# Straight-line code, a DMA transpose in the last stage, and K and Q projections from rounded parts

### What is the reference?

```python
# x: (128, 64, 128) float32, ctx the same; 16 heads of 8
x = x + tanh(g_xattn[0]) * attn(layernorm(x), ctx, ctx, ...)       # 16 heads, softmax
x = x + tanh(g_ffn[0])   * moe(layernorm(x), ...)                  # 4 experts, 128 -> 256 -> 128
x = x + tanh(g_xattn[1]) * attn(layernorm(x), ctx, ctx, mask, ...) # masked
x = x + tanh(g_ffn[1])   * ffn(layernorm(x), ...)

def attn(query, key, value, Wq, bq, Wk, bk, ...):
    q = query @ Wq.T + bq
    k = key @ Wk.T + bk
    ...

def ffn(x, w1, conv_w, conv_b, w2):
    h = bit_linear(x, w1)                    # rows of x rounded to integers of -128..127
    h = depthwise_conv1d(h, conv_w, conv_b)  # 512 channels, 3 taps along the sequence
    h = silu(h)
    return bit_linear(h, w2)                 # rows of h rounded to integers, w2 ternary

def act_quant(x):
    scale = 127.0 / clip(max(abs(x), axis=-1), 1e-05)
    return clip(round(x * scale), -128, 127) / scale
```

### What does the change do?

All loops are written out as straight code. In the last stage the four transposes of TensorE and the copy from PSUM are gone: ScalarE now makes the integers (`integers`), and a DMA issued by SyncE transposes them from `q2b` to `q2t` in SBUF; the small scale `sc_l` moves from ScalarE to VectorE. The layer norm of that stage takes three steps on GpSimd in place of four. In both attention stages K and Q of most groups are the sum of three products of rounded parts (high and low of the weights and of the input); the low parts come from GpSimd, the high part of the context too, and that of the normalised input from ScalarE. The parts lie in buffers of other stages.

```diff
@@ -217,14 +216,13 @@
             for t in range(first, last + 1):
                 step(t, t % mod, lambda k: 0 <= t + k < T)
 
-        def run_tiles(eng, step, lead, lag, lo=2, T=T, first=None, before=(), body=2, mod=2):
+        def run_tiles(eng, step, lead, lag, lo=2, T=T, first=None, before=(), mod=2):
 
 
 
 
 
             before = dict(before)
-            n = (T - lead - lo) // body
 
             def straight(first, end):
                 for t in range(first, end):
@@ -233,16 +231,11 @@
                     step(t, t % mod, lambda k: 0 <= t + k < T)
 
             straight(-lead if first is None else first, lo)
-            if lo in before:
-                before[lo]()
-            with eng.Fori(0, n) as i:
-                for k in range(body):
-                    step(i * body + (lo + k), (lo + k) % mod, lambda k: True)
-            straight(lo + body * n, T + lag)
-
-
-
-        TILES8 = dict(body=8, mod=8, lo=8)
+            straight(lo, T + lag)
...
-        LN_STEPS = 4
+        LN_STEPS = 3
 
         def ln_rstd(pool, t, par):
-
-            m = LN_STEPS * t
-
-            def step(out, a, b, op):
-                pool.tensor_tensor(out, a, b, op).then_inc(s["ln_ready"], 1)
 
             wait(pool, "ln_mv", t + 1)
             wait(pool, "xn_ready", t - 1)
-            step(ln_ve[:, par, :], ln_mv[:, par, 1:2], const[:, C_EPS:C_EPS + 1], ALU.add)
-            step(ln_nm[:, par, :], ln_mv[:, par, 0:1], const[:, C_NEG:C_NEG + 1], ALU.mult)
-            wait(pool, "ln_ready", m + 2)
-            step(ln_rs[:, par, :], ln_ve[:, par, :], const[:, C_POW:C_POW + 1], ALU.pow)
-            wait(pool, "ln_ready", m + 3)
-            step(ln_nr[:, par, :], ln_nm[:, par, :], ln_rs[:, par, :], ALU.mult)
+            pool.tensor_tensor(ln_ve[:, par, :], ln_mv[:, par, 1:2], const[:, C_EPS:C_EPS + 1], ALU.add)\
+                .then_inc(s["ln_ready"], 1)
+            wait(pool, "ln_ready", LN_STEPS * t + 1)
+            pool.tensor_tensor(ln_rs[:, par, :], ln_ve[:, par, :], const[:, C_POW:C_POW + 1], ALU.pow)\
+                .then_inc(s["ln_ready"], 1)
+            wait(pool, "ln_ready", LN_STEPS * t + 2)
+            pool.tensor_scalar(ln_nr[:, par, :], ln_mv[:, par, 0:1], ln_rs[:, par, :], -1.0, ALU.mult, ALU.mult)\
...
+        ctx_hi, ctx_lo = mx_hi[:, 0, :], mx_lo[:, 0, :]
+        xn_hi, xn_lo = mx_hi[:, 1, :], mx_lo[:, 1, :]
+        w_hi = f_wk_hi[:, TAPS - 1, 0:2 * P].rearrange("p (w d) -> p w d", w=2)
+        w_lo = f_wk_lo[:, TAPS - 1, 0:2 * P].rearrange("p (w d) -> p w d", w=2)
...
-            def store(t, par, has):
-                wait(sp, "x_out", t + 1)
-                sp.dma_start(out[bass.ds(t, 1)].rearrange("o p d -> p (o d)"), x_tile(t)).then_inc(stored, 16)
-
-            run_tiles(sp, store, 0, 0)
+            def ffn(t, par, has):
+                if has(0):
+
+                    in_registers(sp, t + 1, t - 1)
+                    sp.wait_ge(s["const_in"], 16)
+                    wait(sp, "q2_int", t + 1)
+                    wait(sp, "out_mm", t - 1)
+                    sp.dma_start_transpose(q2t[:, par, :].rearrange("p (c n) -> p c n", c=FC), q2b[:, par, :])\
+                        .then_inc(q2t_in[par], 16)
+                if has(-2):
+                    wait(sp, "x_out", t - 1)
+                    sp.dma_start(out[bass.ds(t - 2, 1)].rearrange("o p d -> p (o d)"), x_tile(t - 2)).then_inc(stored, 16)
+
+            lead_in(ffn, 0, T + 1)
...
+            def split_ctx(L, n, gp):
+                in_registers(pool, n, parts_done(L, n))
+                pool.wait_ge(s["const_in"], 16)
+                pool.wait_ge(ctx_ld[gp], group_loads(n, gp))
+                wait(pool, "k_mm", n)
+                pool.tensor_scalar(ctx_hi, ctx_t[:, gp, :], const[:, C_ONE:C_ONE + 1], 0.0, ALU.mult, ALU.add)\
+                    .then_inc(s["ctx_hi_done"], G)
+                wait(pool, "ctx_hi_done", parts_done(L, n))
+                pool.tensor_tensor(ctx_lo, ctx_t[:, gp, :], ctx_hi, ALU.subtract).then_inc(s["ctx_lo_done"], G)
+
+            def split_xn(L, n):
+                in_registers(pool, n + G, n, parts_done(L, n))
+                pool.wait_ge(s["const_in"], 16)
+                wait(pool, "xn_copied", n + G)
+                wait(pool, "q_mm", n)
+                pool.tensor_tensor(xn_lo, xn_t[:], xn_hi, ALU.subtract).then_inc(s["xn_lo_done"], G)
+
...
+                    if j == 1 and has(3) and not whole(t, 1):
+                        split_xn(L, n + 3)
...
+                    if j == 2 and has(6) and not whole(t, -2):
+                        split_ctx(L, n + 6, gpar)
...
-            def copy_xn(src):
+            def split_qk_weights(L):
+                act.wait_ge(s["w0_in" if L == 0 else "w1_in"], 16)
+                act.activation(w_hi, w_t[:, L, 0:2, :], ACT.Copy).then_inc(s["w_hi_done"], 1)
+
+            def copy_xn(src, parts=False):
+                if parts:
+                    act.activation(xn_hi, src, ACT.Copy)
                 act.activation(xn_t[:], src, ACT.Copy).then_inc(s["xn_copied"], G)
...
-            def late_scale(t, par):
-                wait(act, "sc_v", t + 5)
-                wait(act, "x_out", t - 1)
-                act.activation(sc_l[:, par:par + 1], sc_i[:, 1 - par, 1:2], ACT.Copy, scale=f_s[:, 6:7])\
-                    .then_inc(s["sc_late"], 1)
+            def integers(t, par):
+
+                wait(act, "q2_ready", t + 1)
+                if not isinstance(t, int) or t >= 2:
+                    act.wait_ge(q2t_in[par], q2t_loads(t - 2, par))
+                act.activation(q2b[:, par, :], q2[:, par, :], ACT.Identity, bias=const[:, C_NRND:C_NRND + 1])\
+                    .then_inc(s["q2_int"], 1)
 
             def ffn(t, par, has):
                 if has(-1):
                     silu(t - 1, 1 - par)
                 if has(2):
                     quantise(t + 2, par)
-                if has(-4):
-                    wait(act, "q2_tr", t - 3)
-                    wait(act, "out_mm", t - 5)
-                    act.activation(q2t[:, par, :], bank[PT], ACT.Copy).then_inc(s["q2_copied"], 1)
-                if has(-3):
-                    late_scale(t - 3, 1 - par)
                 if has(4):
 
                     ln_apply(act, t + 4, par, "q1_done", t + 3)
+                if has(-2):
+                    integers(t - 2, par)
                 if has(2):
                     copy_xq(t + 2, par)
...
-                if has(-3):
-
-                    wait(dve, "q2_ready", t - 2)
-                    wait(dve, "q2_tr", t - 4)
-                    dve.tensor_scalar(q2b[:, o, :], q2[:, o, :], ROUND, 127.0, ALU.subtract, ALU.min)\
-                        .then_inc(s["q2_int"], 1)
                 if has(-5):
                     wait(dve, "out_mm", t - 4)
                     wait(dve, "sc_late", t - 4)
                     dve.scalar_tensor_tensor(out=x_tile(t - 5), in0=bank[6][:, 0:P], scalar=sc_l[:, o:o + 1],
                                              in1=x_tile(t - 5), op0=ALU.mult, op1=ALU.add).then_inc(s["x_out"], 1)
+                if has(-3):
+                    wait(dve, "x_out", t - 4)
+                    dve.tensor_scalar(sc_l[:, o:o + 1], sc_i[:, par, 1:2], f_s[:, 6:7], None, ALU.mult)\
+                        .then_inc(s["sc_late"], 1)
...
+            def project_parts(w, hi, lo, name):
+                pe.matmul(bank[FRONT], w_hi[:, w, :], hi, start=True, stop=False)
+                pe.matmul(bank[FRONT], w_hi[:, w, :], lo, start=False, stop=False)
+                pe.matmul(bank[FRONT], w_lo[:, w, :], hi, start=False, stop=True).then_inc(s[name], G)
...
                     if j == 0 and has(4):
-                        pe.wait_ge(ctx_ld[1 - gpar], group_loads(n + 4, 1 - gpar))
-                        wait(pe, "xn_copied", n + 4 + G)
-                        project_k(L, 1 - gpar, bank[FRONT])
+                        f = n + 4
+                        if whole(t, 0):
+                            pe.wait_ge(ctx_ld[1 - gpar], group_loads(f, 1 - gpar))
+                            wait(pe, "xn_copied", f + G)
+                            project_k(L, 1 - gpar, bank[FRONT])
+                        else:
+                            if isinstance(t, int):
+                                pe.wait_ge(s["w_lo_done"], L + 1)
+                            wait(pe, "ctx_lo_done", parts_done(L, f))
+                            wait(pe, "xn_copied", f + G)
+                            project_parts(1, ctx_hi, ctx_lo, "k_mm")
                     if j == 1 and has(3):
                         wait(pe, "k_ready", n + 3 + G)
-                        project_q(L, bank[FRONT])
+                        if whole(t, 1):
+                            project_q(L, bank[FRONT])
+                        else:
+                            wait(pe, "xn_lo_done", parts_done(L, n + 3))
+                            project_parts(0, xn_hi, xn_lo, "q_mm")
...
-                    wait(pe, "q2_copied", t - 3)
```

(63 more changed lines are left out.)

### Where does the old version spend its time?

The page is one execution under the profiler, slowest core; times in us unless marked ns, Lnnn a source line. Parts: engine busy times, 40 slices in busy tenths (PEclk is TensorE's granted clock), DMA queues, the critical chain, the costliest instruction groups (busy, mean ns, idle before and its releaser), DMA issues. The chain is left out here.

```text
span 975.9 us, 36779 instructions
## 1 busy us (share of the span) xinstructions
PE 939.5 (96%) x11854; PEld 743.1 (76%) x11854; DVE 825.3 (85%) x2349; ACT 746.1 (76%) x1709; POOL 589.0 (60%) x1232
## 2 busy tenths in 40 slices
PE   6999999999989999999899999999999999999997
PEld 4777777777879999998877777776777677777775
DVE  7888888899878888888787888888887788888896
ACT  5877778788877777776657777777778878888885
POOL 6555554545436555656886545545454388888884
PEclk9999999999999999999999999999999999999998
DMA  3501111000000000000001000000000000000001
GB/s 112 181 25 43 29 35 43 21 21 12 13 2 1 0 0 0 0 0 1 2 11 25 13 12 21 11 21 11 21 11 2 2 12 22 22 24 22 22 22 31
DMA packets 19360, 21.49 MB, mean 22 GB/s; under 512 B 3552, under 2 KB 12000, under 8 KB 19296
## 3 DMA queue, kind: packets, MB, share of 16 engines
q1 hardware_dynamic: 19296, 20.68, 7.0%
HBM read 16.48 MB, written 4.19 MB: 21 GB/s over the span
## 5 line engine op out<-in xcount | busy, mean ns | idle before, releaser
L948 DVE TENSOR_REDUCE smax<-score 128x16 f32<-128x1024 f32 x128 | 156.6, 1224 | 61.1 <-PE score L1372 45.9
L1318 PEld LDWEIGHTS bank<-vb,prob_t 128*64 128x64 f32 x4096 | 130.2, 138 | 50.8 <-issue 38.0
L957 DVE TENSOR_TENSOR prob<-score,smax 128x512 f32<-128x512 f32 x256 | 164.8, 685 | 1.3
L600 ACT ACTIVATE prob_t<-bank 128x512 f32<-128x512 f32 x256 | 139.0, 595 | 18.4 <-PE bank L1293 6.0
L595 ACT ACTIVATE prob<-prob 128x512 f32<-128x512 f32 x256 | 147.5, 631 | 4.5 <-DVE prob L957 4.5
L1318 PE MATMUL bank<-vb,prob_t 128*64 128x18 f32 x4096 | 142.5, 212 | 0.9
L1293 PE MATMUL bank<-const,prob 128*128 128x128 f32 x1024 | 132.9, 273 | 0.7 <-DVE x_all L1058 0.7
L412 POOL TENSOR_SCALAR kj<-k_sb,const 128x512 f32<-128x512 f32 x124 | 85.5, 697 | 75.1 <-issue 40.7
L606 ACT ACTIVATE o_t<-bank,b_col 128x128 f32<-128x128 f32 x128 | 48.8, 381 | 94.0 <-PE bank L1293 93.7
L1293 PEld LDWEIGHTS bank<-const,prob 128*128 128x128 f32 x1024 | 115.6, 140 | 1.6 <-DVE x_all L1058 1.1
L673 ACT ACTIVATE eb_t<-eb,gwt 128x128 f32<-128x128 f32 x256 | 81.2, 390 | 41.0 <-POOL eb_acc L453 24.6
(11 more groups left out here) (162 smaller groups left out, 2356.9 us busy)
## 6 DMA issues: line engine op xcount, KB each, us to landing
ctx_t<-in_ctx SPq DMA_DIRECT2D x32, 256.0 KB, 2.6
x_all<-in_x SPq DMA_DIRECT2D x16, 256.0 KB, 3.0
out_x<-x_all SPq DMA_DIRECT2D x64, 64.0 KB, 1.5
ew<-in_ew SPq DMA_DIRECT2D x2, 512.0 KB, 6.1
f_cw<-in_f_cw SPq DMA_DIRECT2D x1, 768.0 KB, 7.4
w_t<-in_w_attn SPq DMA_DIRECT2D x2, 256.0 KB, 4.1
f_w<-in_f_w SPq DMA_DIRECT2D x2, 256.0 KB, 6.7
eb<-in_L_ffn_eb SPq DMA_DIRECT2D x1, 256.0 KB, 6.5
```

Source lines behind the costliest of these rows:

```text
L600: act.activation(prob_t[:, 4 * half:4 * half + 4, :].rearrange("p i q -> p (i q)"), bank[(PT, PT2)[half]], ACT.Copy).then_inc(s["p_copied" ...
L948: dve.tensor_reduce(smax[:].rearrange("p (r h) -> p r h", r=RH), sc, AX.X, ALU.max).then_inc(s["smax_done"], 1)
L957: dve.tensor_tensor(prob[:, par, half * 512:(half + 1) * 512].rearrange("p (r h k) -> p r h k", r=2, k=S), sc[:, g], m.unsqueeze(3).to_bro ...
L1318: last = pe.matmul(bank[OV][q, i * 2 * VW:(i + 1) * 2 * VW], prob_t[:, i, q], vb[:, k // G, v0 + b * NPAIR + i, :, :].rearrange("p h v -> ...
```

### How long did it take before?

| | |
|---|---|
| median of 3 runs | 976.72 us (976.52 to 977.28) |
| the profiled execution | 977.75 us, span 975.9 us |
| TensorE busy | 939.5 us (96%), 11854 matmuls |
| VectorE busy | 825.3 us (85%) |
| ScalarE busy | 746.1 us (76%) |
| GpSimd busy | 589.0 us (60%) |
| 520 to 620 us (second attention): TensorE, VectorE, ScalarE, GpSimd busy | 99.38, 82.76, 75.67, 52.11 us |
| 800 to 900 us (last stage): the same | 96.31, 88.71, 82.93, 88.11 us |
| mean granted TensorE clock | 0.994 |
| out of `x_all`, 64 stores of 64 KB | median 1.5 us from issue to landing |

### Faster or slower?

The edit saved 3.1% of the run time.

The changed kernel took 945.68 us, the median of 4 runs (944.54 to 948.64), against 976.62 us before (975.33 to 977.28) on the same chip: a ratio of 0.9689, with a 95% interval of 0.9669 to 0.9709. The granted clock of TensorE was 0.992 against 0.994.

The account below looks back on a forecast made before the run. The prediction took TensorE to bound both the attention and feed-forward stages. From 976.7 us it took 9.5 (projections), 12 (transposes) and 6 (loops), giving about 949 us, with a range of 930 to 975 us.

Parts of the forecast that it names:

- the one for the loops: End of loop passes: straight code gives back 4 us over 13 four-tile passes, and 2 us or so in other stages.
- the 12 us for the four transposes: Feed-forward stage: the transposes of the integers hold TensorE 0.20 us a tile; over 62 tiles its share gives 12 us.
- Projections: Both attention layers: three products of rounded parts take 0.79 us against 0.96 us for a whole projection, giving 9 to 10 us.
- The DMA transpose stays hidden: Feed-forward stage: the transpose has nearly two tiles, over 5 us, between the rounding and the product that reads it.
- the way to 995 us: Feed-forward stage: DMA transposes of 7 us, two in flight, pace tiles at 3.5 us; about 995 us; chance of slower 0.13.

### Why the prediction came near, and which of its steps missed

The forecast was 949 us with a range of 930 to 975; the kernel takes 945.7 us in place of 976.6. The direction and the main mechanisms held. Of the three sizes, the one for the loops was half of what they gave, and the 12 us for the four transposes came out near for only half of its reason; these two lean opposite ways, so that the sum came so near is in part luck.

The main cause of the 31 us is the removal of the loops, together with a last stage that can use it: straight code alone took 11.3 us off, and putting the loops back into the changed kernel costs up to 25.4 us, since its DMA transpose pays almost nothing in loops. Put one after the other, the three parts are of like size:

| kernel | median, us | step, us |
|---|---|---|
| before | 976.62 | |
| straight code alone | 965.34 | 11.3 |
| and the last stage with the DMA transpose (whole projections) | 954.72 | 10.6 |
| and projections from rounded parts (the changed kernel) | 945.68 | 9.0 |
| the changed kernel with all its loops put back | 971.06 | -25.4 |

The kernel before took 976.3 to 977.7 us beside these runs, so a step of this table is good to about 1 us.

- **Projections: right in size.** I took a whole fp32 projection at 0.96 us and three products of rounded parts at 0.79 us, and summed 9 to 10 us. The trace shows products 0.32 and 0.23 us apart and steps that fell from 4.25 to 4.09 us; with the parts taken out alone the kernel took 954.72 us, 9.0 us more. The 0.79 us was too low, though: the next product starts 0.87 to 0.88 us after the first of the three. The step is 0.16 us shorter all the same, since the first of them also starts 0.08 us sooner behind the transposes ahead of it than the fp32 product did. Of such products the Trainium skill, page FP8 and Floating Point Precision, section TensorE Precision Notes, says that true fp32 goes through the array in four passes (high and low parts, all four products). The trace agrees in direction: leaving out the product of the two low parts makes a projection 0.16 us shorter, less than the quarter of 0.96 us that the passes alone would give.
- **Loops: mis-sized.** "Straight code should give back about 0.3 us for each of 13 passes, 4 us, and 2 us or so at the passes of the other stages", 6 us in all. Straight code alone took the kernel before to 965.34 us, 11.3 us less, and in its trace 7.1 us lie in the last stage (200.0 to 192.9 us), against the 4, and 5.0 us ahead of it, against the 2. Taking the loops out of the otherwise changed kernel is worth up to 25.4 us; that run also had one register computation more on GpSimd, which the loop needed and which may be 4 to 5 us of it (an estimate from GpSimd's idle time there, 0.17 us a tile against 0.10). I had priced a pass by its one long tile; the steps inside the pass are longer too. With VectorE's loop in the last stage put back alone, its four tiles took 3.25, 2.80, 2.69 and 2.79 us against 2.68 us on average in straight code, and VectorE also stood idle at its register computations where no pass ended.
- **The four transposes: near in size, for half the reason.** "Over 62 tiles TensorE's share gives 12 us" took TensorE's 0.20 us a tile as the price. With four like products put back on TensorE alone, the kernel took 951.36 us, 5.7 us more. TensorE stands some 0.15 us in a tile for GpSimd's integers, and the products partly fit in there: the time from its last convolution product to the transpose of these integers fell from 0.38 to 0.26 us. With the whole arrangement of before put back (transposes, VectorE's rounding, ScalarE's copy), it took 957.11 us, 11.4 us more. So that the total was near 12 is luck: half of it came with the passes moved between VectorE and ScalarE, which the sum had left at nothing.
- **The parts were added, but they don't add.** The last stage takes 200.0 us in the kernel before; 199.7 us with loops and the DMA transpose; 192.9 us straight with TensorE's transposes; 183.1 us with both. The same transpose is worth 0.3 us in loops and 9.8 us in straight code (the first figure a lower bound, for the added register computation). In loops the chain from VectorE's mean over GpSimd's layer norm and integers to their transpose on TensorE sets the tile, and time taken off TensorE only turns into waiting: with the DMA transpose in loops TensorE was busy 90.9 of 100 us in this stage, against 96.3 in the kernel before and 98.5 in the changed one. One loop, VectorE's in the last stage, put back alone made the kernel take 957.31 us and the last stage 10.5 us longer: 0.81 us for each of 13 passes, of which 0.42 us is idle time at the end of the pass.
- **The DMA transpose stays hidden: right.** It lands 2.4 us after its issue, with some 2.5 us left before the product that reads it; the way to 995 us didn't open. Only at the very end, where tiles follow each other with nothing between, does TensorE wait for it, 4.3 us in three waits. On its speed, the Trainium skill, page Advanced Engine Details and Errata, section X-Bar Transpose (TRN2), says that such transposes are as fast as regular transfers. In the trace a transpose of 128 KB lands in 2.4 us and a plain store of 64 KB in 1.8 us, which doesn't contradict it at these two sizes. In engine time it wasn't as cheap: over 785 to 930 us the DMA engines were busy 34.2% for 10.63 MB, against 6.9% for 3.02 MB of stores alone in the kernel before. With the stores at that price, the 7.1 MB of transposes took about 1.6 times as much engine time for a byte (an estimate).

### What carries over to other kernels?

Before a loop is priced, look at every tile of a pass, not at the long one alone, and ask which chain between engines has no slack: an engine with idle time left (VectorE, busy 92 of 100 us in the last stage) can still own it, and 0.4 us at the end of its pass is then paid in full and more. Work taken off the busiest engine pays only down to the next chain, so write the loops out first and judge the other changes in straight code. To price work on an engine, put the same amount back on that engine alone and compare with the whole change undone.

### What did the runs show of the hardware?

- The end of a loop pass left VectorE idle with nothing to wait for, once in four steps: 0.40 us in the kernel before, 0.42 us where it was the only engine with a loop, 0.49 us with all loops put back. In the changed kernel's straight code such idle time before its instructions sums to 0.6 us over 785 to 930 us. The Trainium skill, page Advanced Engine Details and Errata, section Control Flow Timing, has a compare-and-branch at about 108 ns. In the trace of VectorE's loop the branch is a record of 56 ns (13 of them), the engine's next record starts 0.19 to 0.21 us after its start, and register computations of 40 to 75 ns around it take part of the rest.
- A DMA transpose of 128x512 bf16 between two SBUF tiles occupied SyncE for 1.19 us and landed in 2.4 us (largest 3.5), one every 2.7 us. The core's packets rose from 19360 to 54272 and the mean busy share of its DMA engines in the last stage from 0.07 to 0.35, while the plain stores beside it landed in 1.8 us in place of 1.5.
- Two 128x512 subtractions of 1.27 to 1.29 us and a 0.70 us pass more per group on GpSimd did not lengthen the attention steps without a projection (4.47 and 3.87 us with and without them).
